# One transpose per convolution chunk, spread to the four points through DRAM, in a fused attention and point-convolution kernel

### What is the reference?

```python
def layer0(x):                        # attention, 12 heads of 32
    xt = gn(x).reshape(B, 384, 1024).transpose(0, 2, 1)
    q, k, v = heads(xt @ qkv_w.T)
    attn = softmax(q @ k.T * 32 ** -0.5) @ v
    return (merge(attn) @ proj_w.T + proj_b).transpose(...)

def layer1(x):                        # depthwise 11x11 kernels, made of 4 points
    d = relu(1 - abs(weight_coord - kernel_coord).sum() / radius)   # 4 x 121
    kernels = flip(transpose((weights @ d).reshape(384, 11, 11)))   # weights: 384 x 4
    return depthwise_conv(x, kernels, padding=5)

x = x + layer0(gn(x))                 # gn: 32 groups, eps 1e-5
x = x + layer1(gn(x))                 # x: 16 x 384 x 32 x 32, float32
```

### Which lines change?

Each chunk's rows are scaled once on ScalarE (normalised, not weighed), with the point no longer part of the block: the 128 columns are the 128 pixels of the chunk, `y x h`. One transpose turns them to 128x128, ScalarE or VectorE copies this to SBUF, and a DMA writes it to `z_rows` in DRAM (64 KB), as 32 rows (pixel y, x) of 512 values (h, channel). A second DMA reads each row four times, into four neighbouring partitions (256 KB). GpSimd multiplies the 128x512 by the channels' weights, which now stand along the free axis (`convw_s`), and writes `z`. Transposes run 7 chunks ahead of the products, reads 5, weighing 1. `DIRECT` is empty, so the branches for it do nothing. 15 chunks of the first image stand beside the attention, two more ahead of the projection, and seven behind it around and after the second image's group norm.

```diff
-Z_RING = 3
-Z_ON_ACT = ((0, 0, 1), (0, 0, 0))
+Z_RING = 4
+SPREAD_RING = 6
 ZW_RING = 4
-POOL_POINTS = 2
+DIRECT = ()
+TURN_AHEAD = 7
+IN_AHEAD = 5
+WEIGH_AHEAD = 1
+SCALED_RING = 4
+TURNED_RING = 6
+Z_ON_ACT = ((0, 0, 1), (0, 0, 1))
...
-    order.append(("load_y", 1))
-    for c in range(CONV_BESIDE, CONV_LAST):
-        order += conv(0, c)
-    for i in range(CT * QC):
-        order += project(1, i)
-    for c in range(CONV_LAST, CONV_NORM):
-        order += conv(0, c)
-    order += norm_y(1) + weigh_first(1)
...
+    order += conv_to(CONV_FIRST, 1)
+    for i in range(CT):
         order += project(1, i)
+    order += conv_to(CONV_LAST, 1)
+    for i in range(CT, CT * QC):
+        order += project(1, i)
+    order += conv_to(CONV_NORM, 1)
+    first, rest = norm_y(1)[:2], norm_y(1)[2:]
+    order += first + conv_to(CONV_NORM + 1, 1) + rest + conv_to(CONV_NORM + 2, 1) + conv_to(CHUNKS * BATCHES, 2)
...
-CONV_FROM = 82.5
-CONV_BESIDE = 20
-CONV_LAST = 21
-CONV_NORM = 22
+CONV_FROM = 85.5
+CONV_BESIDE = 15
+LEADS = (4.7, 3.7, 2.2, 1.7)
+CONV_LAST = 16
+CONV_FIRST = 17
+CONV_NORM = 18
...
+            def z_out(b, c):
+
+                sp.wait_ge(turned_ready[z_on_act(b, c)], z_count(b, c))
+                n = moved_count(b, c) % TURNED_RING
+                sp.dma_start(z_rows[CHUNKS * b + c].rearrange("q (h c) -> (q h) c", c=P), turned_z[n]).then_inc(z_written[n], 16)
+
+            def z_in(b, c):
+
+                n = moved_count(b, c)
+                sp.wait_ge(z_written[n % TURNED_RING], 16 * (n // TURNED_RING + 1))
+                if n >= SPREAD_RING:
+                    sp.wait_ge(z_weighed, n - SPREAD_RING + 1)
+                sp.dma_start(spread_z[n % SPREAD_RING],
+                             z_rows[CHUNKS * b + c].unsqueeze(1).to_broadcast([P // POINTS, POINTS, QN])).then_inc(z_landed[n % SPREAD_RING], 16)
...
             def turn_chunk(b, c):
...
-                blocks = zw[:, c % ZW_RING].rearrange("c h y p x -> c h (y p x)")
-                for at in range(ACROSS):
-                    mm = pe.transpose(ps[:, at * P:(at + 1) * P], blocks[:, at], ident_s[:])
...
+                    pe.wait_ge(scaled_ready, n + 1)
+                    mm = pe.transpose(ps[:, 0:P], rows, ident_s[:])
                 mm.then_inc(turned, 1)
...
-            def weigh(b, c):
-                wait_weigh(act, b, c)
-                for p in range(POOL_POINTS, POINTS):
-                    rows, zw_p, scale, shift_p = weighed(b, c, p)
-                    act.activation(zw_p, rows, ACT.Identity, bias=shift_p, scale=scale).then_inc(act_weighed, 1)
+            def scale_chunk(b, c):
...
+                act.activation(scaled[n % SCALED_RING].rearrange(form, h=ACROSS, x=BLOCK_X), chunk_rows(b, c), ACT.Identity,
+                               bias=shift[1][:, 0:1], scale=rstd[1][:, 0:1]).then_inc(scaled_ready, 1)
...
             def weigh(b, c):
-                wait_weigh(pool, b, c)
-                pool.tensor_tensor(pool_carrier[:, c:c + 1], halfpow[:], halfpow[:], ALU.add)
-                for p in range(POOL_POINTS):
-                    rows, zw_p, scale, shift_p = weighed(b, c, p)
-                    pool.tensor_scalar(zw_p, rows, scale, shift_p, ALU.mult, ALU.add).then_inc(pool_weighed, 1)
+                n = moved_count(b, c)
...
+                pool.wait_ge(z_landed[n % SPREAD_RING], 16 * (n // SPREAD_RING + 1))
+                if CHUNKS * b + c >= Z_RING:
+                    pool.wait_ge(conv_full, CHUNKS * b + c - Z_RING + 1)
+                part = spread_z[n % SPREAD_RING].rearrange("q (h c) -> q h c", c=P)
+                pool.tensor_tensor(z[(CHUNKS * b + c) % Z_RING], part, convw_s[:, c // CHUNKS_CT].unsqueeze(1).to_broadcast([P, ACROSS, P]),
+                                   ALU.mult).then_inc(z_weighed, 1)
...
             def turn_out(b, c):
...
-                dve.tensor_copy(z[:, c % Z_RING], side[BANK["turn", b, c]][:].rearrange("q (h c) -> q h c", c=P)).then_inc(z_ready[0], 1)
+                dve.tensor_copy(turned_z[n % TURNED_RING], side[BANK["turn", b, c]][:, 0:P]).then_inc(turned_ready[0], 1)
```

More of the change, by code:

```diff
@@ L87, in window_of, with direct, turn_place, moved_count @@
     return next(w for w, window in enumerate(WINDOWS) if row in window[2])
+def direct(b, c):
+    return b == BATCHES - 1 and c in DIRECT
+def turn_place(b, c):
+    order = sorted(range(CHUNKS), key=lambda n: (n - (DIRECT_AHEAD if direct(b, n) else TURN_AHEAD), n))
+    return CHUNKS * b + order.index(c)
+def moved_count(b, c):
+    return sum(not direct(n // CHUNKS, n % CHUNKS) for n in range(CHUNKS * b + c))
+def direct_count(b, c):
+    return sum(direct(n // CHUNKS, n % CHUNKS) for n in range(CHUNKS * b + c))
 def z_on_act(b, c):
@@ L95, in z_count @@
 def z_count(b, c):
-    return sum(z_on_act(b, c) == z_on_act(n // CHUNKS, n % CHUNKS) for n in range(CHUNKS * b + c + 1))
+    return sum(z_on_act(b, c) == z_on_act(n // CHUNKS, n % CHUNKS) and not direct(n // CHUNKS, n % CHUNKS)
+               for n in range(CHUNKS * b + c + 1))
 def window_bank(b, ct, w):
@@ L170, in norm_y, with upto, turns_until @@
     def norm_y(b):
-        return group_norm(b, 1) + [("norm_weights", b)]
-    def weigh_first(b):
-        return [("weigh", b, c) for c in range(ZW_RING)]
+        return group_norm(b, 1)
+    made = {"conv": CONV_BESIDE, "scale": 0, "turn": 0, "z_in": 0, "weigh": 0}
+    def upto(name, chunk, images):
+        new = range(made[name], max(made[name], min(chunk + 1, CHUNKS * images)))
+        made[name] += len(new)
+        at = {turn_place(*divmod(n, CHUNKS)): divmod(n, CHUNKS) for n in range(BATCHES * CHUNKS)} if name in ("scale", "turn") else {}
+        return [at.get(n, divmod(n, CHUNKS)) for n in new]
+    def turns_until(n, images):
+        keys = [m - (DIRECT_AHEAD if direct(*divmod(m, CHUNKS)) else TURN_AHEAD) for m in range(CHUNKS * images)]
+        return sum(key <= n for key in keys) - 1
     def project(b, i):
@@ L179, in turned, with conv @@
     def turned(b, c):
-        return [("turn", b, c), ("turn_out", b, c)]
+        if direct(b, c):
+            return [("repeat", b, c), ("turn", b, c), ("weigh_out", b, c)]
+        return [("turn", b, c), ("turn_out", b, c), ("z_out", b, c)]
     def values(b, t):
         return [("v", b, t, ct) for ct in range(CT)] + [("v_out", b, t)]
[L185 to L194, removed]
+    def conv(b, c, images):
+        n = CHUNKS * b + c
+        jobs = ended(b, c - 1)
+        last = turns_until(n, images)
+        for at in upto("turn", last, images):
+            jobs += [("scale",) + to for to in upto("scale", turn_place(*at) + 1, images)]
+            jobs += turned(*at)
+        jobs += [("z_in",) + at for at in upto("z_in", n + IN_AHEAD, images) if not direct(*at)]
+        jobs += [("weigh",) + at for at in upto("weigh", n + WEIGH_AHEAD, images) if not direct(*at)]
         jobs += [("conv", b, c)]
@@ L198, in conv, with conv_to @@
         return jobs
+    def conv_to(end, images):
+        return [job for at in upto("conv", end - 1, images) for job in conv(*at, images)]
     def ended(b, c):
@@ L329, in schedule @@
     start = CONV_FROM
-    spread(start - 5, start, weigh_first(0))
-    spread(start, LAST, [job for c in range(CONV_BESIDE) for job in conv(0, c)])
+    place(start - 10, ("load_w",))
+    each = (LAST - start) / CONV_BESIDE
+    for n in range(CHUNKS):
+        at = start + min(n, CONV_BESIDE) * each + max(n - CONV_BESIDE, 0) * LATE_EACH
+        for name, lead in zip(("scale", "turn", "z_in", "weigh"), LEADS):
+            if at - lead < LAST + (TURN_LATE if name != "weigh" else 0):
+                for to in upto(name, n, 1):
+                    place(at - lead, *(turned(*to) if name == "turn" else [(name,) + to]))
+        if n < CONV_BESIDE:
+            place(at, *ended(0, n - 1), ("conv", 0, n))
     for x in range(HALVES):
@@ L653, in build @@
         carrier = sb("carrier", [P, 1])
-        pool_carrier = sb("pool_carrier", [P, CHUNKS])
-        xn_hi = sb("xn_hi", [P, CT, TOK], F32R)
-        xn_lo = sb("xn_lo", [P, CT, TOK], F32R)
+        with ExitStack() as until_projected:
+            xn_hi, xn_lo = [until_projected.enter_context(nc.sbuf_tensor(name, [P, CT, TOK], F32R)) for name in ("xn_hi", "xn_lo")]
+        with ExitStack() as once_projected:
+            spread_home = once_projected.enter_context(nc.sbuf_tensor("spread_home", [P, (SPREAD_RING + COPIES) * QN + C], F32))
+        kept = sb("kept", [P, 2 * CT * TOK], F32)
         y_first = sb("y_first", [P, CT, TOK])
@@ L677, in build @@
         stages = [stage, zw[:].rearrange("c r h y p x -> c (r h y p x)").rearrange("c (a n) -> c a n", a=2).bitcast(F32R)]
-        z = stage[:].rearrange("q a n -> q (a n)")[:, 0:Z_RING * ACROSS * P].rearrange(
-            "q (r h c) -> q r h c", r=Z_RING, c=P).bitcast(F32)
+        z = [stage[:].rearrange("q a n -> q (a n)").bitcast(F32)[:, QN * n:QN * n + QN].rearrange("q (h c) -> q h c", c=P) for n in range(Z_RING)]
```

(103 more changed lines are left out.)

76 lines of the change are left out of this document (38 added, 38 removed).

### What did one profiled run look like?

The page is one execution under the profiler, slowest core; times in us unless marked ns, Lnnn a source line. Parts: engine busy times, 40 slices in busy tenths (PEclk is TensorE's granted clock), DMA queues, the critical chain, the costliest instruction groups (busy, mean ns, idle before and its releaser), DMA issues.

```text
span 531.5 us, 8478 instructions; the slowest of 8 cores (528.3 to 531.5 us)
## 1 busy us (share of the span) xinstructions
PE 513.4 (97%) x2878; PEld 345.9 (65%) x2878; DVE 374.4 (70%) x631; ACT 310.4 (58%) x603; POOL 395.1 (74%) x310
## 2 busy tenths in 40 slices
PE   5979999999999999999999999999999999998997
PEld 5868655644565456677665666544467776787997
DVE  3689996676766777656587668777765678674654
ACT  2811665678665665667656645566877687406450
POOL 5510499989999789999997996799997454317560
PEclk9999999999999999999999999999999999998999
DMA  7381381015500253006070005410000101301111
GB/s 221 89 196 41 121 193 46 2 60 123 135 6 9 74 120 81 1 2 190 23 167 22 1 22 120 108 35 1 22 3 21 41 2 60 120 0 41 41 41 40
DMA packets 21027, 35.08 MB, mean 66 GB/s; under 512 B 7224, under 2 KB 9720, under 8 KB 20984
## 3 DMA queue, kind: packets, MB, share of 16 engines
q1 hardware_dynamic: 20840, 34.15, 24.4%
q10 hardware_dynamic: 144, 0.39, 0.4%
HBM read 12.23 MB, written 3.24 MB: 29 GB/s over the span
## 4 chain that ended last, share of the span: by engine, by line
PE 76%; DVE 9%; DMA 6%; SPq 4%; ACT 2%; issue 2%; POOL 1%; ACTq 0%; DVEq 0%; POOLq 0%
PE acc_o L1058 14%; PE side L1118 9%; PE side L1043 8%; PE side L1022 8%; DVE halfmax L1539 7%; PE side L1010 6%; PE score_t L1043 5%; PE score_t L1022 4%; PE acc_d L1070 4%; SPq L940 3%; PE side L1153 3%; PE score_t L1098 2%; DMA qp<-maxrow 2%; PE score_t L1153 2%; PE side L1098 2%
## 5 line engine op out<-in xcount | busy, mean ns | idle before, releaser
L1539 DVE TENSOR_REDUCE halfmax<-side 128x1 f32<-128x512 f32 x236 | 155.5, 682 | 57.7 <-PE side L1022 57.0
L807 POOL TENSOR_TENSOR probsum<-probsum,probs 128x1024 f32<-128x1024 f32 x72 | 170.4, 2433 | 0.0
L1283 ACT ACTIVATE probs<-side 128x512 f32<-128x512 f32 x232 | 132.0, 601 | 56.4 <-PE side L1043 54.5
L807 POOL TENSOR_TENSOR probsum<-probs 128x1024 f32<-128x1024 f32 x48 | 114.0, 2406 | 51.5 <-ACT probs L1283 51.5
L1022 PE MATMUL side<-kp,qp 96*128 96x512 f32 x236 | 96.1, 418 | 2.5 <-DMA qp<-stage 1.9
L1043 PE MATMUL side<-qp,kp 97*128 97x512 f32 x232 | 93.4, 410 | 0.8 <-DMA qp<-maxrow 0.4
L1539 DVE TENSOR_REDUCE halfmax<-score_t 128x1 f32<-128x512 f32 x121 | 80.8, 681 | 17.2 <-PE score_t L1022 17.1
L1058 PE MATMUL acc_o<-probs,v 128*32 128x512 f32 x768 | 92.3, 598 | 0.0
L1283 ACT ACTIVATE probs<-score_t 128x512 f32<-128x512 f32 x121 | 72.2, 601 | 33.4 <-PE score_t L1043 32.0
L1022 PEld LDWEIGHTS side<-kp,qp 96*128 96x128 f32 x236 | 44.4, 189 | 36.6 <-issue 19.6
L1118 PE MATMUL side<-tent,stage 128*128 128x182 f32 (+5 forms) x288 | 55.5, 337 | 0.0
(11 more groups left out here) (187 smaller groups left out, 784.0 us busy)
## 6 DMA issues: line engine op xcount, KB each, us to landing
qp<-stage SPq DMA_DIRECT2D x72, 128.0 KB, 2.4
kp<-zw SPq DMA_DIRECT2D x69, 128.0 KB, 2.4
rden<-den_rows SPq DMA_DIRECT2D x11, 256.0 KB
attn<-in_x SPq DMA_DIRECT2D x4, 512.0 KB, 4.5
y_first<-in_x SPq DMA_DIRECT2D x6, 256.0 KB, 5.9
y_first<-in_x SPq DMA_DIRECT2D x3, 512.0 KB, 6.8
out_y<-y_first SPq DMA_DIRECT2D x3, 512.0 KB, 2.7
v<-in_x SPq DMA_DIRECT2D x3, 512.0 KB, 5.6
```

Source lines behind the costliest of these rows:

```text
L807: e.tensor_tensor(total, before, probs[:, u % PROB_RING, heads, :], ALU.add).then_inc(done, 1)
L1283: act.activation(probs[:, u % PROB_RING, j, :], side[BANK["scores", u, j]][:], ACT.Exp, scale=SCALE).then_inc(exp_done, 1)
L1539: dve.tensor_reduce(halfmax[:, half, col, keys:keys + 1], side[BANK["smax", a, k]][:], AX.X, ALU.max).then_inc(smax_read, 1)
```

### How fast was the old version?

| what | value |
|---|---|
| time, median of 3 runs | 534.2 us (533.54 to 534.99) |
| time of the profiled execution | 533.33 us |
| its span, slowest core (all: 528.3 to 531.5) | 531.5 us |
| TensorE products busy | 513.4 us, 97% |
| VectorE / ScalarE / GpSimd busy | 374.4 / 310.4 / 395.1 us |
| share of the chain of waits: TensorE / VectorE / DMA | 76% / 9% / 6% |
| TensorE busy in 380 to 420 us | 39.75 of 40 us |
| TensorE busy in 480 to 490 us, at granted clock 0.83 | 8.47 of 10 us |
| TensorE busy in 490 to 520 us, at granted clock 1.00 | 30.0 of 30 us |
| GpSimd busy in 380 to 420 us / 490 to 520 us | 32.05 of 40 / 16.8 of 30 us |
| DMA: moved, mean rate | 35.08 MB, 66 GB/s |

### Did it help?

The kernel now needs 1.4% less time.

| what | before | after |
|---|---|---|
| time, median of 4 runs | 534.6 us (533.54 to 535.2) | 526.7 us (525.61 to 529.31) |
| ratio of the times, 95% interval | | 0.9863 (0.9831 to 0.9896) |
| time of the profiled execution / its span | 533.33 / 531.5 us | 529.31 / 527.5 us |
| spans of the eight cores | 528.3 to 531.5 us | 519.6 to 527.5 us |
| DMA: moved, mean rate | 35.08 MB, 66 GB/s | 50.99 MB, 97 GB/s |

The account below looks back on a forecast made before the run. The prediction took TensorE to bound the kernel at the convolution: 534.2 us, less 15.8 for transposes saved over 48 chunks, plus 2 at the second image's start, gave 520.4 us. It predicted 520.5 us, 80% range 514.5 to 528.

Parts of the forecast that it names:

- 0.44 us for four and 0.11 us for one: On TensorE, one transpose per chunk instead of four takes off 0.33 us, for all 48 chunks 15.8 us.
- what is added must fit in 1.46 us: The added GpSimd and DMA work per chunk must fit in the 1.46 us that a chunk then costs.
- GpSimd's 1.28 us: GpSimd weighs a chunk's 128x512 elements in one instruction, 1.28 us by its nearest row; fits, with little room.
- the DMA engines' 1.1 us a chunk: 256 packets per chunk, 1.6 us of sixteen engines at the queue's average price, estimated at 1.1 us as short ones are cheaper.
- The trip's latency: Write and read at about 2.4 us each, plus copies and weighing: some 8 us, inside the 10 us turns run ahead.
- TensorE is full beside the attention: TensorE is full there too, so the 0.33 us should count for all 48 chunks: 15.8 us.
- The 2 us added for the longer path at the second image's start: The longer path is exposed there; seven first-image chunks cover it, but four transposes wait for scaled rows: 2 us added.
- What it named for the other side: DMA traffic or GpSimd sets the pace, 2.2 us a chunk in the last 24 and beside the projection: near 538 us.

### Why the direction was right and the size was not

The main cause of the measured gain is the three transposes that each of the 48 chunks no longer needs. With those three put back as idle work, and everything else of the change kept, the kernel took 535.0 us, 1.0014 (0.999 to 1.0037) times the kernel before. All 8 us of the gain hang on them. The forecast took 0.44 us for four and 0.11 us for one from the chain of waits; after the change the chain shows 0.11 us for the one. That step was right.

The main cause of the missing 6 us is the traffic of the DRAM trip, the read's bytes above all. The forecast was 534.2 - 15.8 + 2 = 520.4 us; 526.7 us were measured. With the write and the read left out, and GpSimd's 1.27 us a chunk kept, the kernel took 520.5 us. With the trip kept and only the read cut to a quarter of its bytes, it took 521.6 us in 32 packets of 2 KB and 521.0 us in 128 packets of 512 B. The step that failed is "what is added must fit in 1.46 us": the forecast set GpSimd's 1.28 us and the DMA engines' 1.1 us a chunk against TensorE's 1.46 us, found both smaller, and charged the trip nothing in steady state. Its rates were not far off. The queue's share from 485 to 510 us is 0.80 after the change and 0.11 without the trip (medians of the cores). The last 22 chunks, from the third chunk of the second image to the last product, took 36.5 us, 1.66 us each, so the trip used 0.69 x 1.66 = 1.15 us of the sixteen engines per chunk. The weighing took 1.27 us in that stretch, against 1.28 forecast. What was wrong is to conclude from two rates below the pace that nothing waits:

- Landing times were taken from the earlier trace rows, 2.4 us, from a DMA that seldom meets another. At a share of 0.8 the 64 KB write landed in 3.3 us and the 256 KB read in 3.7 us. On core 3 they took 2.8 to 6.0 us from 481 to 519 us. With a quarter of the read's bytes the same write landed in 1.7 us, and the last 22 chunks went from 36.5 to 31.6 us.
- GpSimd, when nothing is late, starts one instruction every 1.23 us, and TensorE wants one for every 1.46 us. So after a late landing it regains some 0.2 us a chunk, and a delay of 1 us lasts for four or five chunks. With half of its work left out the last 22 chunks took 34.5 us.

The trip's latency was the forecast's other argument: some 8 us inside the seven chunks, 10 us, by which transposes run ahead. That was too little reserve for the last 22 chunks. With write and read further ahead they took 33.8 us, but the kernel stayed at 528.6 us, since the second image started 2.3 us later.

The Trainium skill ("DMA: Bandwidth & Descriptors", in Anatomy of one DMA) puts a transfer at about 2.0 us plus its bytes over 436 GB/s, from a fit of another issuing path; my estimate by it is 2.2 us for 64 KB and 2.6 us for 256 KB. The 64 KB transfers landed a little sooner than that where the queue was light (1.7 and 1.9 us), and both transfers landed later after the change (3.3 and 3.7 us). The same page of the Trainium skill (Latency and other measured facts) says that the fixed part is smaller under a lighter load on the memory. The untouched write, 3.3 us beside the full read and 1.7 us beside a quarter of it, goes the same way, though no run separates the load on the memory from that on the DMA engines.

Point by point, by stretches of TensorE's program (medians of the cores):

- Ahead of the second image's projection, 17 chunks at 0.33 us should have saved 5.6 us. Measured 1.9, once four chunks moved behind the projection are allowed for, and 1.5 of them lie ahead of the first chunk's products: an attention product there (the 641st record into `acc_o`) started at 388.8 us instead of 390.3, and kernels with the same attention scatter from 388.4 to 390.3 us. From that record to the projection the kernel before took 72.6 us, which is 64.9 without the 7.7 us of the four chunks that the change moved behind the projection, and the kernel after 65.0. So beside the attention the change saved next to nothing.

  A second step failed here: the forecast held that TensorE is full beside the attention, so that every chunk's 0.33 us counts. In this stretch TensorE stood idle for 0.3 us before and for 3.3 us after. Without the trip it was 1.9 us, with a quarter of the read's bytes 2.0 and 2.2, and with the whole traffic but half of GpSimd's weighing 1.2. So about 1.3 of the 3 us of new waits come from the trip's traffic, and 2.1 of them go when GpSimd has half the work; its weighings took 1.58 us on average from 400 to 440 us on core 3 instead of 1.27, with the trip and without it, and no run isolated why.

  Another 0.86 us are the denominators' products, which a changed placement constant raised from 208 to 216 records. Some 2 us stay open. The three transposes put back cost only 4.4 us in this stretch.
- From the projection's end to the third chunk of the second image the forecast allowed 9 x 0.33 - 2 = 1 us of gain. Measured 3.8. The 2 us added for the longer path at the second image's start were not needed: seven chunks of the first image cover it, and leaving the trip out changed nothing there (16.4 us both times).
- In the last 22 chunks 22 x 0.33 = 7.3 us should have come. Measured 1.9 (2.5 as the median of each core's own stretch): 38.4 before, 36.5 after, and 31.6 without the trip. Of the 5.4 us missing here 4.9 returned with the trip left out. The last 0.5 us are no wait: as transposes now run seven chunks ahead, only 14 chunks' transposes fall in this stretch and 19 did before, which is 19 x 0.44 - 14 x 0.11 = 6.8 us.

That the kernel without the trip took 520.5 us, almost the forecast's own sum, is luck in part. Even there the stretch ahead of the projection saved 3.1 us instead of 5.6 and the last one 6.8 instead of 7.3, and the one between saved 3.8 instead of 1, so the errors cancelled.

The forecast's range of 514.5 to 528 us held the result, with 1.3 us to spare. What it named for the other side, DMA or GpSimd setting the pace, did occur in the last stretch through late landings, at 1.66 us a chunk and not at the 2.2 us that it priced at 538 us.

### What carries over to other kernels?

Two producers that each need less time per step than the consumer do not make a free pipeline: take the landing times from a queue loaded as it will be, and ask how fast the stage behind can catch up after one late transfer. Here sixteen DMA engines at a share of 0.8, ahead of an engine with some 0.2 us of reserve in 1.46 us, gave back 6 of 14 us. A DMA that repeats data pays for every repeat: the 48 reads move 256 KB each for rows of 64 KB, and what was read from HBM rose from 12.23 to 25.01 MB. With a read of 64 KB instead, TensorE had nothing to wait for in the last 22 chunks.

### What did the runs show of the hardware?

- Here a DMA's landing depended on its neighbours more than on its own size: the unchanged 64 KB write to DRAM landed in 3.3 us beside reads of 256 KB a chunk (share 0.80, 234 GB/s) and in 1.7 us beside reads of 64 KB a chunk (share 0.42, 126 GB/s), while the 256 KB read beside it landed in 3.7 us.
- 32 packets of 2 KB and 128 packets of 512 B cost the same: shares of 0.42 and 0.42, 126 and 128 GB/s, 521.6 and 521.0 us (shares and rates: medians of the cores from 485 to 510 us). Four times as many packets of a quarter of the size made no difference at this rate.
- The transposes of 128x128 in float32 cost 0.11 us each on TensorE, alone between the products or four in a row, though each one's record lasts 0.27 us.
